# One exponential for two banks, a bank pair for each turned tile, and projections of q and k placed earlier in a two-layer transformer

### Which function is being tuned?

```python
def layer(x, Wq, Wk, Wv, Wo, gate_w, up_w, down_w):
    xn = layernorm(x)
    scores = einsum("bhqd,bhkd->bhqk", q, k)          # q, k, v = projections of xn
    att = softmax(where(causal, scores, -inf) / sqrt(16))
    ctx = einsum("bhqk,bhkd->bhqd", att, v)
    return x + ctx @ Wo + bo + (silu(g) * u) @ down_w  # g, u = projections of xn
```

### What was edited?

The exponentials of the two banks of a pair become one instruction over 128 x 1024 elements. A turned tile of x takes a pair of banks of its own instead of half of one. In the planner the projections of q and k of the second layer get a table of places (`OCTET_AT`; before 14, 16, 18, 20, 22, 24, 26, 28), the values are placed later, the tiles of x closer together, additions of the bias eight microseconds apart instead of two, and `EARLY` and `BESIDE`, which say how far ahead of its place a step may be taken, are changed.

```diff
-          "tanh": 0.5, "exp": 0.5, "oev": 0.5, "hhi": 0.53}
+          "tanh": 0.5, "exp": 0.92, "oev": 0.5, "hhi": 0.53}
...
+BIAS_APART = 8.0
...
-EARLY = 4.0
+EARLY = 2.0
...
-BETWEEN, BESIDE = 2.0, 1.0
+BETWEEN, BESIDE = 2.0, 0.0
 S_APART, T_APART = 2.0, 1.5
-LN_AT = (0.5, 0.5, 1.0, 1.0)
+LN_AT = (0.3, 0.3, 0.6, 0.6)
 X_AT = (12.0, 18.5)
 Q_AT = (0.8, 2.5)
+OCTET_AT = (13.3, 15.8, 17.8, 18.45, 21.5, 23.8, 25.8, 27.8)
...
-V_AT_STAGE = (13.5, 21.5)
+V_AT_STAGE = (14.6, 22.5)
...
-        free = 0.0
-        if tt % 2 == 0:
-            state["x_pair"], free = take_pair("X")
-        g = 2 * state["x_pair"] + tt % 2
+        n, free = take_pair("X")
+        g = 2 * n
...
-        if tt % 2:
-            free_pair(state["x_pair"], done)
+        free_pair(n, done)
 
     def ln_tile_ready(l, b, kind, tt, own=-1):
-        free = 0.0 if tt % 2 else pair_free()
+        free = pair_free()
...
-            ready = max(ready, done + 2.0)
+            ready = max(ready, done + BIAS_APART)
...
+        j = JOBS * u + 2 * i
+        done = place("act", max(e, p_freed(j + 1)), "exp", j, u, i, n)
         for job in (2 * i, 2 * i + 1):
-            j = JOBS * u + job
-            done = place("act", max(e, p_freed(j)), "exp", j, u, job, 2 * n + job % 2)
-            end["p", j] = place("pool", done, "mask", j, job)
+            end["p", JOBS * u + job] = place("pool", done, "mask", JOBS * u + job, job)
         free_pair(n, done)
...
-        timed.append((2.0 * (octet - 1), w_qk(*((kind, 1, b, m, b, octet) for kind in "qk"))[0]))
+        timed.append((OCTET_AT[octet - 2 * KT], w_qk(*((kind, 1, b, m, b, octet) for kind in "qk"))[0]))
...
-        banks = [ctx.enter_context(nc.psum_tensor(f"bank{i}", [P, 512], F32)) for i in range(2 * SLOT_PAIRS)]
+        pairs = [ctx.enter_context(nc.psum_tensor(f"pair{i}", [P, 2, 512], F32)) for i in range(SLOT_PAIRS)]
...
-            return banks[2 * slot_of[g // 2] + g % 2]
+            return pairs[slot_of[g // 2]][:, g % 2, :]
...
-                    pool.wait_ge(exp_done, n_exp[j])
+                    if j % 2 == 0:
+                        pool.wait_ge(exp_done, n_exp[j])
...
-                    _, j, u, job, g = s
-                    act.wait_ge(t_made, t_count(u, job // 2))
-                    if j >= PRING:
-                        act.wait_ge(pv_done, 4 * n_pv[(j - PRING) // JOBS])
-                    act.activation(p32[:, j % PRING, :], bank_of(g)[:, :], ACT.Exp, scale=SCALE
+                    _, j, u, i, n = s
+                    act.wait_ge(t_made, t_count(u, i))
+                    if j + 1 >= PRING:
+                        act.wait_ge(pv_done, 4 * n_pv[(j + 1 - PRING) // JOBS])
+                    act.activation(p32[:, j % PRING:j % PRING + 2, :], pairs[slot_of[n]][:, :, :], ACT.Exp, scale=SCALE
                                    ).then_inc(exp_done, 1)
...
-                if kind in ("P", "X"):
+                if kind == "P":
                     pe.wait_ge(g_freed, max(n_g_free[2 * last], n_g_free[2 * last + 1]))
+                elif kind == "X":
+                    pe.wait_ge(g_freed, n_g_free[2 * last])
...
-                    pe.wait_ge(exp_done, max(n_exp[JOBS * u + job] for job in jobs))
+                    pe.wait_ge(exp_done, n_exp[JOBS * u + jobs[0]])
...
-                    if g % 2 == 0:
-                        wait_pair(g // 2)
+                    wait_pair(g // 2)
```

### What does the profiler show before the change?

The page is one execution under the profiler, slowest core; times in us unless marked ns, Lnnn a source line. Parts: engine busy times, 40 slices in busy tenths (PEclk is TensorE's granted clock), DMA queues, the critical chain, the costliest instruction groups (busy, mean ns, idle before and its releaser), DMA issues.

```text
span 811.1 us, 19165 instructions
## 1 busy us (share of the span) xinstructions
PE 769.3 (95%) x7172; PEld 589.6 (73%) x7172; DVE 520.8 (64%) x1536; ACT 406.4 (50%) x756; POOL 403.7 (50%) x549
## 2 busy tenths in 40 slices
PE   7899999999999999999979989997989989999996
PEld 4788888877777876687657767674766767787764
DVE  7777765677765678766578668515776857765323
ACT  2253455466655556545535564452364635645630
POOL 4344555555755554455435544357454644555631
PEclk9999999999999999999999999999899999999999
DMA  6557347463736363637784373289628586833331
GB/s 220 135 190 165 116 145 159 115 150 101 159 110 141 117 142 108 141 103 155 206 159 161 87 149 100 68 194 216 168 100 166 157 173 195 150 118 108 96 103 66
DMA packets 71932, 113.79 MB, mean 140 GB/s; under 512 B 21144, under 2 KB 21144, under 8 KB 71832
## 3 DMA queue, kind: packets, MB, share of 16 engines
q1 hardware_dynamic: 71840, 112.57, 55.3%
HBM read 87.04 MB, written 25.43 MB: 139 GB/s over the span
## 4 chain that ended last, share of the span: by engine, by line
PE 79%; DVE 7%; DMA 6%; SPq 4%; issue 2%; ACT 2%; POOL 0%; DVEq 0%; ACTq 0%
PE bank L1347 63%; PE bank L1491 6%; PE bank L1475 4%; PE bank L1457 4%; SPq L940 3%; DMA w_raw<-weights_in 2%; DVE bank L1292 2%; DMA k_op<-qk_scratch 1%; DMA m_scratch<-m_rows 1%; DMA q_op<-m_scratch 1%; DVE gate L1254 1%; DVE xt_lo L1221 1%; ACT gate L1099 1%; PE bank L1367 1%; DMA x<-x_in 1%
## 5 line engine op out<-in xcount | busy, mean ns | idle before, releaser
L1045 POOL TENSOR_TENSOR w_lo<-w_raw,w_hi 128x512 fp32r<-128x512 f32 x202 | 264.2, 1319 | 124.6 <-ACT w_hi L1087 122.0
L1292 DVE CUSTOM_DVE_ANT_0 bank<-bank,causal 128x128 f32<-128x128 f32 (+3 forms) x512 | 237.0, 520 | 76.1 <-PE bank L1457 75.3
L1067 POOL TENSOR_SCALAR_AFFINE_SELECT p<-p 128x256 f32<-128x256 f32 (+1 forms) x320 | 118.2, 370 | 256.5 <-ACT p L1080 248.9
L1080 ACT ACTIVATE p<-bank 128x512 f32<-128x512 f32 x320 | 173.6, 597 | 119.2 <-PE bank L1475 118.7
L1347 PE MATMUL bank<-xt_hi,w_hi 64*128 64x512 f32 x1008 | 206.0, 400 | 13.5 <-DVE h L1263 4.8
L1347 PE MATMUL bank<-xt_lo,w_hi 64*128 64x512 f32 x1008 | 201.6, 391 | 0.0
L1347 PE MATMUL bank<-xt_hi,w_lo 64*128 64x512 f32 x1008 | 201.3, 391 | 0.0
L1087 ACT ACTIVATE w_hi<-w_raw 128x512 fp32r<-128x512 f32 x202 | 120.8, 631 | 33.5 <-DMA w_raw<-weights_in 17.0
L1347 PEld LDWEIGHTS bank<-xt_hi,w_hi 64*128 64x128 f32 x1008 | 98.4, 187 | 38.8 <-DVE h L1263 6.2
L1347 PEld LDWEIGHTS bank<-xt_hi,w_lo 64*128 64x128 f32 x1008 | 98.3, 187 | 18.6
L1347 PE MATMUL bank<-w_hi,h_hi 64*128 64x512 f32 x528 | 108.8, 405 | 3.1 <-ACT p L1080 1.4
(11 more groups left out here) (74 smaller groups left out, 700.6 us busy)
## 6 DMA issues: line engine op xcount, KB each, us to landing
w_raw<-weights_in SPq DMA_DIRECT2D x202, 256.0 KB, 3.1
qk_scratch<-qk_parts SPq DMA_DIRECT2D x24, 512.0 KB, 3.6
q_op<-qk_scratch SPq DMA_DIRECT2D x96, 128.0 KB, 4.7
o_scratch<-o_t SPq DMA_DIRECT2D x32, 256.0 KB, 3.1
k_op<-qk_scratch SPq DMA_DIRECT2D x48, 128.0 KB, 7.7
context<-o_scratch SPq DMA_DIRECT2D x16, 256.0 KB
inverse<-r_scratch SPq DMA_DIRECT2D x16, 256.0 KB
k_op<-k_scratch SPq DMA_DIRECT2D x48, 64.0 KB, 5.2
```

The lines of the kernel that those rows point to most:

```text
L1045: pool.tensor_tensor(w_lo[:, c % SPLIT, :], w_raw[:, c % RAW, :], w_hi[:, c % SPLIT, :].bitcast(F32), ALU.subtract).then_inc(split_done, 1)
L1067: pool.affine_select(out=view, in_=view, compare_op=ALU.is_ge, fill=0.0, base=0, pattern=[[0, n], [1, P]] if n == 2 else [[1, P]], channel ...
L1080: act.activation(p32[:, j % PRING, :], bank_of(g)[:, :], ACT.Exp, scale=SCALE).then_inc(exp_done, 1)
L1292: last = dve.tensor_tensor_reduce(out=bank[:, at:at + n], in0=bank[:, at:at + n], in1=causal[:, 512 - n:], scale=1.0, scalar=LOWEST, op0=A ...
```

### How fast was the old version?

| what | value |
|---|---|
| median of 3 runs | 811.23 us (810.88 to 814.6) |
| the profiled execution's own time | 813.03 us |
| its span in the profile | 811.1 us |
| TensorE (PE) busy | 769.3 us (95%) |
| weight loads (PEld) busy | 589.6 us (73%) |
| VectorE (DVE) busy | 520.8 us (64%) |
| ScalarE (ACT) busy | 406.4 us (50%) |
| GpSimd (POOL) busy | 403.7 us (50%) |

### Did it help?

New time over old: 0.9892, so faster.

The changed kernel takes 804.97 us (median of 21, 800.34 to 812.44) against 814.02 us before (median of 21, 810.88 to 817.1): ratio 0.9892, 95% interval 0.9865 to 0.9918. The spread of the changed kernel goes with TensorE's clock: executions with a mean granted clock of 0.989 to 0.995 took 800.3 to 803.2 us, those with 0.979 to 0.982 took 809.3 to 812.4 us.

A forecast was written before the change was run, and what follows sets the result against it. TensorE, busy for 769.33 of 811.00 us, was taken to set the end, leaving 41.7 us of idle time and lower-clock time to win; 811.2 - 10 + 2 = 803 us, range 793 to 815.

The forecast's parts named there:

- The forecast hole: Start of the second layer's attention, 540 to 580 us: 7.2 us of TensorE idle time, to be closed by the change.
- a slow group of 24 matmuls: Behind the load of k_op in the second layer's attention: takes 5.49 us, against 2.73 us for the same group elsewhere.
- a late load of keys: Load of k_op landing at 555.8 us; with projections 0.7 of a stage earlier it should land before the score blocks want it.
- Earlier places of q and k: Second layer's q and k projections 0.7 of a stage earlier: closing the hole and keeping the clock gives about 10 us.
- most of its saving: ScalarE's exponentials: one somewhat shorter than two of 597 ns each; most saving off the path, as ScalarE waits 118.7 us.
- The price of whole pairs: A turned tile takes a whole pair of the four; 2 us given back for this, the later first-bank mask and new order.
- better clock: TensorE's granted clock, 0.83 in the second half of 540 to 580 us, was to be kept up if the hole closed.

### Why the size was right and the mechanism wrong

**The main cause.** The change made the kernel 1.1% faster (804.97 us against 814.02, ratio 0.9892, 0.9865 to 0.9918) through a new order of the work, in which TensorE waits less in the middle of the program: its busy time is the same, 769.3 us, and from 280 to 520 us its idle time fell from 15.05 to 7.39 us. The smallest part of the change that was found to gain as much is the joined exponential with whole bank pairs for the later turned tiles: with all planner numbers as before, and the twelve tiles of the start sharing pairs as before, the kernel took 805.82 us, ratio 0.9891 (0.9824 to 0.9958).

**The forecast hole did not close.** The prediction took some 10 us from one place: 7.2 us of idle time between 540 and 580 us and a slow group of 24 matmuls behind it, all put down to a late load of keys. This step failed, for the load held up 1.85 us of it alone. That part came as forecast: from 540 to 560 us, where 1.92 us were idle, TensorE now has no gap. Of the other 5.25 us, 1.32 went to a step of the feed-forward on VectorE and 3.93 to the wait in front of the slow group, which had another cause. The load had landed at 555.8 us, 13 us before the group began at 568.89; what the group waited for was a weight split on GpSimd, which stood behind a block of eight bias additions of 9.98 us. The split ended at 568.79 us and the group's first weight load began at 568.86. In the changed kernel such a split, now behind two additions, ends at 572.96 us and the weight load begins at 573.03; there are 5.35 us of idle time, and the group takes 5.18 us where it takes 2.78 at the full clock, 2.4 us lost against 2.8 before. The error was to add up waits with different causes and to give them all to the one that was named first in the chain. With every bias addition of the kernel before cut to one column, the wait in front of the group fell from 3.93 to 1.0 us and the idle time of the stretch from 7.17 to 3.42 us, and yet the kernel took 811.6 us, ratio 0.999 (0.9966 to 1.0014). So the price was wrong as well: with half of the hole closed the kernel gained at most 0.34%, 2.8 us.

**Earlier places of q and k are not a gain by themselves.** With the new places and the other numbers old, the kernel took 821.28 us, ratio 1.0107; with the old places and the other numbers new, 827.89 us, ratio 1.0195; with only the spacing of the bias additions old, 826.22 us, ratio 1.0175. The planner lays out every engine's order from all its numbers at once, so the parts do not add up. A shift of all the places by 0.1 of a stage left 807.6 us, ratio 0.9921, so the gain does not hang on one exact setting.

**The joined exponential was judged rightly, on the chip.** The prediction let most of its saving fall off the path. Taken apart again in the unchanged order of the changed kernel, it took 806.72 us, ratio 0.9924 (0.9891 to 0.9958), not distinguishable from the change; ScalarE's idle time before the exponentials grew by 10 us as the exponentials shrank. That the planner now books one of 0.92 us for two of 0.5 also changes the order; how much of the gain comes from that and how much from the pairs was not tried.

**The price of whole pairs was named, but not placed.** The prediction gave back 2 us for it and the new order. It falls at the start, where four tiles come in a row: the fourth waits 1.5 to 2.0 us for a pair and the next group 0.38 us, and in some executions the granted clock then falls to 0.50 from 50 to 60 us. It did so in five of the eight profiles with whole pairs at the start, and in none of the three with shared ones. Under the old numbers that cost the difference between a ratio of 0.9991 (0.9959 to 1.0022; 812.21 us, whole pairs at the start) and one of 0.9891 (0.9824 to 0.9958; 805.82 us, shared), some 8 us, with the order of the compute engines the same; the intervals only just part. In the changed kernel the 1.9 us of waiting stay, and the spread of 800.3 to 812.4 us goes with the clock. Its one profile, of an execution of 802.35 us at a mean clock of 0.991, shows no such fall; with only the bias additions cut short, the same order shows one in an execution of 807.6 us at 0.983. So the start probably makes part of the spread there too; that was not tried.

On the clock the Trainium skill, "TensorE: Matmul & The Clock Gate", Part 1, says that it has two levels, set by TensorE's recent activity, and that the moment of change varies from run to run. The traces agree: 0.50 of 2.4 GHz is 1.2 GHz, it followed a stretch with 2.4 us of waiting, and the same order kept 1.00 when that wait was taken away. In all three profiles with 2.4 us of waiting there it fell, and in two of the five with 1.9 us; in the other three it stayed at 1.00.

**Why the number came out.** 803 us was forecast and 804.97 measured by luck: a gain of 7.7 us from 280 to 520 us and one of 3.4 us from 600 to 700 us, neither of them named, stood in for a hole that gave 1.8 us of idle time and no better clock.

### What carries over to other kernels?

When a static plan is changed in several numbers at once, judge the orders and not the numbers: a number that costs 1 to 2% alone can be needed for the gain of the whole. Before crediting a hole to one cause, split it into its waits, and check that each named releaser ended right before the work began: a gap of some tenths of a microsecond points to another, which the kernel's own waits name. Closing it can let the next wait through, so sum the idle time by stretches of both traces before telling a story about one of them. A buffer given out in larger pieces is to be checked where many of them are wanted in a row, and there a wait of 2 us can cost several more through the clock.

### What did the runs show of the hardware?

With the new places and the other planner numbers old, a VectorE instruction on 128 x 32 elements, 0.18 us in the median, took 6.95 us from 606.52 us on, while GpSimd ended a bias addition and ran four masks and four weight splits without a gap. It ended 0.04 us after the last of them; the largest wait of that kernel, 7.8 us on TensorE, lay behind it. The Trainium skill, "SBUF — State Buffer", "Who interferes with whom", says that VectorE and GpSimd share a pair of ports that one of them holds for a whole instruction while the other blocks. The trace agrees that VectorE stood; it stood through a run of instructions here, none of which took over 1.3 us. It does not always: in the changed kernel the same step ended 0.03 us after one weight split (572.92 + 1.27 = 574.19), although the next split followed without a gap (three in a row, from 571.70 to 575.43 us):

```profile
572.92 1.27 POOL L1044 TENSOR_TENSOR w_lo<-w_raw,w_hi 128x512 fp32r<-128x512 f32 x1
573.07 1.15 DVE L1303 TENSOR_SCALAR m_rows<-turned 128x32 fp32r<-128x32 f32 x1
```

One exponential from two banks took 1026 ns, one from a single bank 597 ns; so joining two saves 168 ns, and not half.
